# Cross-attention's final row maximum one ring job later, on two buffers of chunk maxima; self-attention's operand load behind the column scores

### Which function is being tuned?

```python
scores = jnp.einsum('bhqd,bhkd->bhqk', Q, K) / np.sqrt(D_K)
log_w = jnp.log(weights + 1e-20)[:, None, None, :]
attn = jax.nn.softmax(scores + log_w, axis=-1)
out = jnp.einsum('bhqk,bhkd->bhqd', attn, V)
```

### What was edited?

The array of chunk maxima, `pmax`, becomes two, which the groups use in turn. The final maximum of a group leaves the function of its last chunk, and VectorE issues it behind the next job of the ring, whatever that is. The wait of a group's first chunk for the final maximum of the group before goes. In self-attention, SyncE loads the next sequence's operands when the column scores of the sequence before are done; the values and the context tokens still wait for its value products.

```diff
                 def batch(b, s, half, first, last):
                     if not first and not last:
+                        sp.wait_ge(scored, SU * b)
+                        load_self_operands(sp, scr, stacks, b + 1, 1 - s)
                         sp.wait_ge(valued, SU * b)
-                        load_self_operands(sp, scr, stacks, b + 1, 1 - s)
                         load_values(b + 1, 1 - s)
                         context.load(sp, io, b + 1, 1 - s)
...
-        pmax = sb("pmax", [P, 2, 2 * TT, RC + 1])
+        pmax = [sb(f"pmax{i}", [P, 2, 2 * TT, RC + 1]) for i in range(2)]
...
-                def row_max(use, r, a, groups):
+                def row_max(use, r, a, i):
                     j, qt, c, par = cross_banks()[a]
-                    if a == 0 and groups is not None:
-                        dve.wait_ge(maxed, groups)
                     dve.wait_ge(filled, use + 1)
                     if c < RC:
-                        dve.tensor_reduce(pmax[:, par, TT * j + qt, c:c + 1], ring[r][:], AX.X,
+                        dve.tensor_reduce(pmax[i][:, par, TT * j + qt, c:c + 1], ring[r][:], AX.X,
                                           ALU.max).then_inc(drained, 1)
                     else:
-                        dve.tensor_reduce(pmax[:, par, :, c],
+                        dve.tensor_reduce(pmax[i][:, par, :, c],
...
-                    if a == XA - 1:
-                        dve.wait_ge(drained, use + 1)
-                        dve.tensor_reduce(nmax[:], pmax[:], AX.X, ALU.max, negate=True)\
-                           .then_inc(maxed, 1)
+
+                def group_max(uses, i):
+
+                    dve.wait_ge(drained, uses)
+                    dve.tensor_reduce(nmax[:], pmax[i][:], AX.X, ALU.max, negate=True).then_inc(maxed, 1)
...
                 for a in range(XA):
-                    row_max(a, a % 3, a, None)
+                    row_max(a, a % 3, a, 0)
+                group_max(XA, 0)
                 maxima_out(XA, XA % 3, 0, None)
...
                 def batch(b, first, last):
                     use, k = base(b, first), 0
+                    whole = None if first else 1
...
                                 if kind == "scores":
-                                    row_max(use + k, r, a[0], b * G + g + a[1])
+                                    row_max(use + k, r, a[0], (g + a[1]) % 2)
...
+                                if whole is not None:
+                                    group_max(use + k, whole)
+                                    whole = None
+                                if kind == "scores" and a[0] == XA - 1:
+                                    whole = (g + a[1]) % 2
                                 k += 1
```

### What does the profiler show before the change?

How to read it: one execution, slowest core, us unless ns; L and a number is a source line. 1 busy time by engine, 2 the same in 40 slices (tenths; PEclk the granted TensorE clock), 3 DMA queues, 4 the chain that set the end, 5 groups by cost and what they waited for, 6 DMA issues and landing times. The chain is left out here.

```text
span 1016.5 us, 25464 instructions
## 1 busy us (share of the span) xinstructions
PE 918.7 (90%) x8720; PEld 451.8 (44%) x8720; DVE 806.7 (79%) x1738; ACT 595.1 (59%) x697; POOL 160.3 (16%) x231
## 2 busy tenths in 40 slices
PE   2749989999469999999999999999999997999998
PEld 1325555555212333333333333333333324888887
DVE  7955666665769999999999999999999933755555
ACT  2414444445404777887878878888788796422221
POOL 8555222233200000000000000000000003200000
PEclk9978999999758999999999999999999997999999
DMA  5370766668843323242424242414142200000000
GB/s 162 124 202 20 223 231 228 229 231 261 223 151 126 77 44 68 54 76 44 74 43 78 40 76 42 78 39 78 39 78 39 41 2 2 1 11 1 10 10 10
DMA packets 55049, 90.68 MB, mean 89 GB/s; under 512 B 8288, under 2 KB 39264, under 8 KB 54616
## 3 DMA queue, kind: packets, MB, share of 16 engines
q1 hardware_dynamic: 55000, 90.04, 34.0%
HBM read 50.46 MB, written 37.98 MB: 87 GB/s over the span
## 5 line engine op out<-in xcount | busy, mean ns | idle before, releaser
L1273 ACT ACTIVATE x_probs<-S 128x1024 f32<-128x1024 f32 (+1 forms) x416 | 423.6, 1026 | 137.4 <-PE S L1200 126.9
L1312 DVE TENSOR_REDUCE x_pmax<-ring 128x1 f32<-128x512 f32 x768 | 474.0, 681 | 21.7 <-PE ring L1149 18.5
L1176 PE MATMUL U<-x_probs,x_v 128*9 128x256 f32 (+1 forms) x3328 | 258.4, 383 | 0.8 <-ACT x_u L1264 0.4
L1149 PE MATMUL ring<-x_k,x_q 51*128 51x512 bf16 x768 | 211.0, 394 | 21.4 <-DMA x_v<-scr_v 11.7
L1200 PE MATMUL S<-x_q,x_k 54*128 54x256 bf16 (+1 forms) x1664 | 165.4, 277 | 0.6 <-ACT x_probs L1273 0.4
L1200 PEld LDWEIGHTS S<-x_q,x_k 54*128 54x128 bf16 (+1 forms) x1664 | 49.2, 96 | 161.3 <-issue 115.9
L1149 PEld LDWEIGHTS ring<-x_k,x_q 51*128 51x128 bf16 x768 | 64.4, 94 | 95.5 <-DVE x_pmax L1312 62.1
L795 ACT ACTIVATE s_probs<-S 128x1024 f32<-128x1024 f32 x64 | 51.6, 811 | 81.1 <-PE S L735 80.0
L1526 ACT ACTIVATE e_silu<-S 128x512 f32<-128x512 f32 x64 | 38.3, 598 | 100.6 <-PE S L1461 100.6
L1176 PEld LDWEIGHTS U<-x_probs,x_v 128*9 128x9 f32 (+1 forms) x3328 | 49.9, 89 | 98.4 <-issue 77.8
L1287 POOL TENSOR_TENSOR x_mparts<-x_nmax,x_zero 128x8 bf16<-128x8 f32 x32 | 6.4, 200 | 510.6 <-DVE x_nmax L1320 510.6
(11 more groups left out here) (175 smaller groups left out, 929.7 us busy)
## 6 DMA issues: line engine op xcount, KB each, us to landing
scr_ks<-c_k SPq DMA_DIRECT2D x48, 400.2 KB, 6.4
x_k<-scr_ks SPq DMA_DIRECT2D x64, 300.2 KB
scr_v<-c_v SPq DMA_DIRECT2D x8, 936.0 KB, 7.5
x_v<-scr_v SPq DMA_DIRECT2D x32, 234.0 KB
c_ctx<-in_ctxT SPq DMA_DIRECT2D x8, 800.5 KB, 6.2
e_wd<-scr_ks_self SPq DMA_DIRECT2D x8, 384.0 KB, 4.1
x_q<-scr_qs SPq DMA_DIRECT2D x64, 48.0 KB
scr_qs_self<-x_k SPq DMA_DIRECT2D x10, 256.0 KB, 3.8
```

Source lines behind the costliest of these rows:

```text
L1149: pe.matmul(ring[r][:], qb[g][rows, j, qt * P:(qt + 1) * P], kb[g][rows, j, RW * c:RW * (c + 1)], start=True, stop=True)\
L1176: mm = pe.matmul(U[32 * t:32 * t + VW, 0:T], vv[g][0:m, kt, t, :], probs[0:m, (g * KT + kt) % 4, par, j * T:(j + 1) * T], start=(kt == 0), ...
L1273: act.activation(probs[0:m, u % 4, :, :], S[0:m, u % 2, :, :], ACT.Exp)\
L1312: dve.tensor_reduce(pmax[:, par, TT * j + qt, c:c + 1], ring[r][:], AX.X, ALU.max).then_inc(drained, 1)
```

### How fast was the old version?

| | before |
|---|---|
| time, median of 3 runs | 1018.71 us (1018.1 to 1021.01) |
| profiled execution's time | 1018.33 us |
| its span | 1016.5 us |
| its mean granted TensorE clock | 0.956 |
| PE, DVE, ACT, POOL busy, of the span | 90%, 79%, 59%, 16% |

### Faster or slower?

New time over old: 0.9869, so faster.

| | before | after |
|---|---|---|
| time, median of 4 runs | 1018.4 us (1017.86 to 1021.01) | 1006.4 us (1005.33 to 1006.85) |
| ratio, 95% interval | | 0.9869 (0.985 to 0.9888) |
| span of the profiled execution | 1016.5 us | 1004.9 us |
| mean granted TensorE clock | 0.956 | 0.958 |

A forecast was written before the change was run, and what follows sets the result against it. The prediction took VectorE to bind where the change mostly acts, its pipeline emptied once per cross-attention group. Savings of 6 us there and 1.5 us in self-attention gave 1011.2 us, range 1007 to 1017.

The forecast's parts named there:

- the self-attention load: Self-attention: the operand load starts before the last value product instead of after it; taken to save 1.5 us.
- TensorE's waits for that load sum to only 2.1 us: Self-attention: TensorE's waits for the operand load, read from one profile view, as the basis for the 1.5 us taken.
- The final maximum: Cross-attention, group boundaries: second chunk buffer and later final maximum save 0.25 to 0.3 us per group, some 8 us, taken as 6.
- two lost overlaps: Cross-attention, group's end: 0.07 us each, added to the final maximum's 0.34 us for a cost of about 0.45 us.
- Not all of it will arrive: Cross-attention: VectorE, already waiting 7.2 us for TensorE's scores, will wait more often; 8 us cut to 6 us.
- GpSimd's split of the maxima: Its delay costs nothing, the transpose coming nine tiles later, except in the last batch, with the next ring job three on.
- The other side: TensorE takes up all VectorE frees and waits 1.5 us or more in the last batch: about 1021 us; slower given 0.04.

### Why was the prediction too cautious?

The forecast was 1011.2 us with a lower end of 1007 us; the kernel takes 1006.4 us. The direction was right; both terms of the sum were mis-sized, in opposite ways.

- **Main cause: the self-attention load, forecast at 1.5 us.** With the earlier load alone the kernel took 0.9913 of its time before, some 9 us less, and the two traces of the whole change show 7.2 us less in the six sequences of that loop, 1.20 us each. The step that failed was "TensorE's waits for that load sum to only 2.1 us". That was one row of a view that began at 165 us, while the loop runs from 78 to 256 us, and it named one of two operand slots; the same view had 1.0 us more for the other. Over the whole loop the two slots' rows come to 6.2 us, about 1 us in each sequence. The load starts 2.3 us earlier after the change, the wait is gone, and so is VectorE's idle time of 1.24 us behind it. Issuing the same load about 0.8 us later than in the kernel before made it 8.5 us slower, and the waits for the operands rose to 12.3 us.
- **The final maximum, forecast at 0.25 to 0.3 us a group, 8 us, cut to 6 us.** With this part alone the kernel took 0.9958 of its time, 4.3 us less by the ratio; a group gained 0.16 us on average. The mechanism was as described: the final maximum's hold on VectorE fell from 0.31 to 0.09 us, and no row maximum waits for it. (Its cost before was put at 0.45 us, a sum with two lost overlaps; the timeline before has one, and gives 0.41 us, from 568.60, when the next row maximum could have started, to 569.01.) The step that failed here is that this was counted as won in every group. At two of four boundaries the gain was 0.05 us, because VectorE finds no scores there: its two tail reductions are over in 0.76 us, TensorE's next row scores come 0.2 us later, and before the change the final maximum had stood in that gap. At the third, where the norm statistics follow, VectorE had work at once and the gain was 0.22 us. At the fourth, where the loop over sequences turns, it was 0.34 us, for a reason that the forecast didn't have: the branch with which VectorE turns its own loop had stood behind the final maximum, with 0.59 us from this to the next row maximum, and now runs while the tail reductions are still going. With the final maximum put back to its old place, the second buffer kept, it stood behind it again, and 0.24 of the 0.34 us were lost.
- **"Not all of it will arrive", for want of scores**: right, but the cut was too small. VectorE's waits put down to row scores rose from 7.2 to 9.3 us over 23 groups; 17 waits of 0.2 us behind the tail, 3.6 us, are new, and some 1.2 us of the 7.2 had been the loop's turn. With the final maximum put back to its old place, the second buffer kept, the plain groups took 16.26 to 16.28 us, less than after the change (16.34 us): there the old place was free. How much VectorE would gain if TensorE were not in the way is open: row scores ahead of column scores closed the gap, but another wait opened four jobs later and the kernel became slower.
- **GpSimd's split of the maxima, now later, costs nothing except in the last batch**: right. There TensorE's transpose waits 0.52 us for GpSimd, and the stretch became 0.18 us longer.
- **The other side** (TensorE takes up everything and the kernel ends at 1021 us) did not come: about half of the 8 us for cross-attention arrived, and all of the other term and more.

The 0.87 us that went between the two attention stages was not looked into.

### What carries over to other kernels?

A wait row is worth what it sums to over the whole stage and over all names of a rotating buffer: a wait that occurs once per cycle holds the cycle, small as it looks. A load belongs behind the last reader of its own slot, not behind the last step of the iteration; here the cycle then stopped following the DMA's timing (22.44 to 22.49 us, where with the load put back it was 23.55 to 25.41). Before an engine's bubble is counted as time to be won, look at what would feed that engine in its place. VectorE's turn of the loop cost nothing here while reductions issued ahead of it still ran; behind a wait it showed, with some 0.3 us.

### What did the runs show of the hardware?

Leaving work out of a loop can make it slower. With 192 of TensorE's 3,328 value matmuls left out (as the profile counts them, two to a product), it stood without a matmul for 3.2 us (514.28 to 517.47 at the edge below) where the loop over sequences turns, five times in all. Busy time by stretch at one such edge, the kernel after with the products left out (length, PE, PEld, DVE, ACT, POOL busy, granted clock, DMA share, GB/s):

```profile
513.00:514.50 1.50, 1.28 (x19) 0.56 (x14) 1.50 (x4) 1.42 (x2) 0.00 (x0) 1.00 0.01 2
514.50:518.40 3.90, 0.93 (x6) 0.34 (x6) 0.17 (x1) 0.33 (x2) 0.00 (x0) 0.86 0.03 8
518.40:522.00 3.60, 3.60 (x30) 0.82 (x28) 2.67 (x5) 2.21 (x3) 0.80 (x4) 0.50 0.42 93
522.00:526.00 4.00, 4.00 (x32) 1.03 (x30) 2.91 (x7) 2.45 (x3) 0.00 (x0) 0.73 0.94 164
526.00:530.00 4.00, 4.00 (x49) 1.33 (x52) 4.00 (x8) 2.81 (x4) 0.00 (x0) 1.00 0.02 5
```

All engines stand still from 514.7 to 517.5 us, the column scores' wait is put down to issue (3.69 us), and from 517.35 to 524.17 us the granted clock is at 0.50, the lower of the two levels. TensorE's branch, which the trace records at the turn, took 3.3 to 3.9 us these five times, and 0.2 us in the kernels before and after. The queue that carries instructions moved 74 packets, 1.21 MB, in this execution, against 30 packets, 0.49 MB, in the kernels before and after; between 440 and 775 us, inside the loop, it moved 42, against one in the kernel before and none in the kernel after. The Trainium skill ("Runtime: NRT & Kernel Launch", section "Instruction fetch mechanics") says that a taken branch to a page of instructions that isn't at hand forces a fetch, during which the engine stops; the extra packets and the long branch at the loop's edge agree with that. Why the shorter loop meets it and the longer one doesn't, no run here shows.

The value products of four heads, each into its own 32 partitions of U, overlap: eight matmuls took 0.62 us, two took 0.60 us. The Trainium skill ("TensorE: Matmul & The Clock Gate", section "Part 3: Packing small matmuls — row/col tiling") says that small matmuls in different tiles of the array run at the same time, and these rows agree. Taking three of four away freed 0.02 us.

VectorE's turn of the loop, from its branch to its next reduction, took 0.51 us behind the final maximum (518.06 to 518.57), with the scores there since 518.12 us; with reductions still running over it, the edge of the loop has no wait beyond the 0.21 us of a plain boundary.
